# First pass of a two-layer graph network: VectorE's two edge-feature subtractions moved against the selection matrix

## The chip, the cores and the metric

The kernel runs on one core of a Trainium2 chip. The metric is the device time of one execution in microseconds (us). The kernel before the change takes 2666.28 us (median of three runs, 2665.19 to 2673.48).

## What is computed

There are 12500 nodes with 64 features and 212500 edges sorted by target node; each edge has 64 features of its own. The first layer, which the change touches, is cut here to what matters:

```python
h = relu(layernorm(x))
msg = h[src] + edge_feats                        # 212500 x 64
agg = segment_sum(msg, dst, num_segments=12500)
x = x + batchnorm(relu(agg @ W1 + b1) @ W2 + b2)
```

The second layer runs two graph convolutions over the same edges, without edge features, and a normalisation over the whole graph.

## The kernel before, in words

There are three passes over the edges. The first one adds up node rows and edge features (k = 0), the other two are the convolutions (k = 1, 2). Only the first pass is changed. In it the node rows h[src] reach their target nodes in two ways:

- **Windows.** 56 windows of 128 target nodes each go through a dense count matrix. For each window VectorE makes 26 one-hot tiles ("oh", L993), ScalarE makes as many partners ("ob", L1256), TensorE multiplies them into counts ("bld", L1132), ScalarE moves these out of PSUM ("evict", L1270), and TensorE applies the counts to the node table ("app", L1153, 98 matmuls a window). A finished count matrix of 1568 KB is stored to memory on ScalarE's DMA queue ("keep", L1276), 56 times in the pass.
- **Groups.** 167 groups of 1280 edges (the last has 20) cover all edges. SyncE loads a group's edge features, 320 KB ("edges", L1380), into one of two buffers. VectorE splits them into three parts of 16 bits by two subtractions ("rest1" and "rest2", both L1019). VectorE also makes the group's selection matrix ("S", L1003). TensorE multiplies the matrix with the three parts (L1170). For 73 of the 167 groups, spread evenly, it then adds gathered node rows (L1177); GpSimd issues ten indirect gathers for such a group (L1346), into one of four buffers. After that VectorE folds the result ("fold_q", L1026), TensorE turns it ("turn", L1244), and VectorE adds it to the accumulator ("add", L1055).

Every engine works through its list in order. The lists are not written by hand: `make_plan` (L61) gives each step a due time in abstract ticks, and each engine's list is its steps sorted by due time. A window takes 25 ticks, the first pass 1437 ticks, and groups are (1437 - 12) / 167 = 8.53 ticks apart. One oh falls due every 25 / 26 ticks. Only the order of a list is executed; the due times themselves are not waited for.

The waits that matter, by line:

- rest1 waits for its load; rest2 waits for rest1, on the same engine.
- S of group n waits until TensorE has finished group n - 2.
- fold_q of group n waits for TensorE's group n. The turn of group n waits for fold_q of n. TensorE's group n waits for S, for rest2 of n and for fold_q of n - 1.
- A bld waits for its oh; there are 6 oh buffers, so VectorE can be at most 6 ahead.
- The load of group n is issued once TensorE has finished group n - 2. In the first pass SyncE's list holds the 167 loads and nothing else.
- The gathers of a group wait for TensorE to finish the group four gathered groups earlier.

```python
# dve_pass, L1015 to L1019
dve.wait_ge(d_edg[e], (v // NEDGE + 1) * 16)          # rest1
...
dve.wait_ge(v_rest1, v + 1)                           # rest2
...
dve.tensor_tensor(ebuf(e, i + 1)[...], a, upper, ALU.subtract)
# sp_pass
sp.wait_ge(p_q, v - NEDGE + 1)
sp.dma_start(to[0:parts, 0:nt, 0:F], edge_g[g] ...).then_inc(d_edg[v % NEDGE], 16)
```

Of the kernel before, what the change touches and what calls it, by code (L numbers as in the profile page):

```python
# [38 lines left out]
NBANK = 2  # L39
TURN_GAP = 2.6  # L40
BASE_LEAD = 1.6
DENSE = (56, 68, 68)
RED = 2
MARGIN = 1024
# [16 lines left out]
def make_plan(k, D, built, groups, with_gather, at0, J, reach):  # L61
# [4 lines left out]
    pe, act, dve, sp, pool = [], [], [], [], []  # L66
# [14 lines left out]
    for q, (kind, w) in enumerate(seq):  # L81
        last = None
        if kind == "built":
            for i in range(NSUB):
                if k == 0:
                    t = q * NAP + i * NAP / NSUB + 0.1
                else:
                    t = start[q] - 3 * NAP + 2 + i * (3 * NAP - 11) / NSUB
# [16 lines left out]
    for n, g in enumerate(groups):  # L105
        t = first + n * (total - first - 3) / len(groups)
        if k == 2:
            t = min(first + n * (total - first - 9) / (len(groups) - 2), total - 4)
        pe.append((t, "grp", n))
        dve.append((t - 7.0, "S", n))  # L110
        if k == 0:
            sp.append((t - 12.5, "edges", n))
            dve.append((t - 5.2, "rest1", n))
            dve.append((t - 4.2, "rest2", n))
        dve.append((t + 2.4, "fold_q", n))
        use.append((t + 4.6, "grp", n))
    for q in range(D):
# [2 lines left out]
    turn, added, t = {}, [], -100.0  # L120
    for u, (due, kind, v) in enumerate(use):
        t = max(due, t + TURN_GAP)
        turn[kind, v] = u
        pe.append((t, "turn", u))
        if kind == "grp":
            dve.append((t + 2.1 - BASE_LEAD, "base", v))
        dve.append((t + 2.1, "add", u))
# [12 lines left out]
    t = -100.0  # L140
    if k == 0:
        for i, (u, c) in enumerate(done):
            t = max(added[u] + 0.5, t + (9 if i + 1 < len(done) else 3))
# [6 lines left out]
    else:  # L150
        for i, (u, c) in enumerate(done):
            t = max(added[u] + 0.5, t + (12 if i + 1 < len(done) else 4))
# [13 lines left out]
    if k < 2:  # L166
        t = start[D - 1] + NAP + 1.3
# [3 lines left out]
    if k == 1:  # L171
# [4 lines left out]
        t = 0.5  # L176
        for c in range(n_loops):
            t = 0.5 + 1.6 * c
# [3 lines left out]
    if k == 2:  # L182
        sp = [(t, kind, v) for t, kind, v in sp if kind != "fetch" or v >= 3]
        sp.append((start[D - 3] + NAP + 1.0, "xlast", 0))
    cutpos = {n: len([1 for e in ev if e[0] < EARLY]) for n, ev in (("pe", pe), ("act", act), ("dve", dve), ("sp", sp))}
    pe, act, dve, sp = ([(kind, v) for _, kind, v in sorted(e)] for e in (pe, act, dve, sp))
# [5 lines left out]
def bass_gnn_preln_kernel(nc, x, src, dst, edge, W01, b01, W02, b02, gamma, beta,  # L192
# [14 lines left out]
    assert CUTS[-1] == J and len(CUTS) == NCH + 1 and J % 2 == 0 and (J + AP_STEP - 1) // AP_STEP == NAP  # L207
    D0, D1 = DENSE[0], DENSE[1]
    assert D1 == DENSE[2] and RED < D0 < D1
    QG = [(PN * d * (E // NV) - MARGIN) // (P * NT) for d in DENSE]  # L210
    G0 = QG[0]
# [15 lines left out]
    with ExitStack() as ctx:  # L227
# [40 lines left out]
        X1g = arena[:, o_e:o_e + JF]  # L268
        end_slot = (first_slot[2] + DENSE[2]) % NA
        X1f = arena[:, o_A + end_slot * n_A:o_A + (end_slot + 2) * n_A]  # L270
# [646 lines left out]
        for k in range(3):  # L917
            built = (range(D0), range(D0 - RED, D1), ())[k]
            groups = (order0, with_gather[1], with_gather[2])[k]
            pl = make_plan(k, DENSE[k], built, groups, with_gather[k], at0, J, reach)  # L920
            pl["s0"] = first_slot[k]
            plans.append(pl)
            at0 = dict(b=at0["b"] + len(built) * NSUB, d0=at0["d0"] + pl["D"], f0=at0["f0"] + len(groups),
                       u0=at0["u0"] + len(pl["use"]), g0=at0["g0"] + len(pl["gats"]))
# [59 lines left out]
        def dve_pass(k, early=None):  # L984
            pl = plans[k]
            fe = FE if k == 0 else F
            for kind, v in half(pl, "dve", early):
# [105 lines left out]
                elif kind == "count":  # L1093
                    dve.wait_ge(v_fold, pl["d0"] + DENSE[k])
                    dve.tensor_reduce(mm[0:PN, 15:16], cnt[0:PN, 0:DENSE[k]], X, ALU.add).then_inc(v_chk, 1)
# [984 lines left out]
```

## Time and profile before

| what | value |
|---|---|
| median of three runs | 2666.28 us |
| the profiled execution's own time | 2666.62 us |
| span of the profiled execution | 2665.2 us |
| busy over the span: TensorE, VectorE, ScalarE, GpSimd | 89%, 57%, 49%, 71% |
| first pass, first load to last load issued | 108.6 to 1171.1 us |

"PE" is TensorE's matmul, "PEld" its weight load, "DVE" VectorE, "ACT" ScalarE, "POOL" GpSimd, "SP" SyncE, and "SPq" or "ACTq" the sequencer that issues a DMA. "x<-y" names what an instruction writes and reads. An idle time in brackets stands in front of the instruction that ended it, with what it waited for. "issue" is time in which the engine waited for nothing that the profile shows.

### The profile page before, as it was taken

Reading aid. Unit: us, or ns where it says so; the run is one execution under the profiler, and the core shown is the slowest. Engines: PE = TensorE matmul, PEld = TensorE weight load, DVE = VectorE, ACT = ScalarE, POOL = GpSimd, SP = SyncE. Lnnn points to the kernel's source line nnn. Section 1 sums busy time; section 2 is a strip of 40 time slices with the busy share of each in tenths; the row PEclk is TensorE's granted clock in tenths of the full one; section 3 lists DMA queues with packets and bytes.
Section 4 is the critical chain, followed back from the end, with each engine's and each line's share of the span. In section 5 each row is a group of like instructions: output and inputs, shape, how many; then the busy total and the mean of one; then the engine's idle time right before and its main releaser. Section 6 shows DMA issues by size and latency. Waiting matters only on the chain.

```text
span 2665.2 us, 65813 instructions
## 1 busy us (share of the span) xinstructions
PE 2375.4 (89%) x25565; PEld 2216.1 (83%) x25565; DVE 1512.6 (57%) x3844; ACT 1311.3 (49%) x3277; POOL 1901.7 (71%) x1825
## 2 busy tenths in 40 slices
PE   1299989999999999972999999999989999999996
PEld 0288868888888788762999999999989999999996
DVE  9898879989999889857243434344322222222223
ACT  7588878888988888865643434343300000000001
POOL 5777877777777778731777777777617777777773
PEclk9999999999999999995999999999999999999998
DMA  3466556666666565644656565656666666666663
GB/s 110 123 171 181 159 148 187 175 170 181 172 179 173 166 182 160 176 148 148 238 183 217 190 210 185 209 192 211 217 223 225 210 205 215 205 199 207 209 205 143
DMA packets 335243, 493.37 MB, mean 185 GB/s; under 512 B 275519, under 2 KB 278912, under 8 KB 309840
## 3 DMA queue, kind: packets, MB, share of 16 engines
q1 hardware_dynamic: 262960, 279.02, 32.3%
q0 software_dynamic: 57712, 89.59, 14.6%
q10 hardware_dynamic: 14256, 120.43, 11.9%
q8 instruction: 213, 3.49, 0.5%
q14 instruction: 102, 0.84, 0.1%
HBM read 355.63 MB, written 133.27 MB: 183 GB/s over the span
## 4 chain that ended last, share of the span: by engine, by line
POOL 39%; PE 36%; issue 12%; DVE 7%; DMA 3%; ACT 2%; DVEq 0%; ACTq 0%; POOLq 0%; SPq 0%
POOL arena L1346 39%; PE psum L1153 25%; PE psum L1132 3%; PE psum L1177 3%; PE psum L1170 1%; DMA arena<-in_edge_attr_dram 1%; DMA arena<-table,srcT 1%; PE psum L1107 1%; DVE arena L993 1%; ACT arena L1270 1%; DVE arena L1019 1%; ACT acc L1671 1%; DVE arena L859 0%; DMA arena<-counts 0%; PE psum L1194 0%
## 5 line engine op out<-in xcount | busy, mean ns | idle before, releaser
L1346 POOL DMA_INDIRECT arena<-table,srcT x1760 | 1822.8, 1036 | 630.1 <-issue 590.9
L1153 PE MATMUL psum<-arena 128*128 128x193 bf16 (+1 forms) x18816 | 1887.4, 248 | 27.9 <-DMA arena<-counts 21.0
L1153 PEld LDWEIGHTS psum<-arena 128*128 128x128 fp8e4 x18816 | 1639.3, 98 | 96.0 <-DMA arena<-counts 21.5
L1270 ACT ACTIVATE arena<-psum 128x490 uint16<-128x490 f32 (+1 forms) x910 | 632.3, 695 | 425.6 <-PE psum L1132 422.8
L1256 ACT ACTIVATE arena<-iota,modT 128x128 uint8<-128x128 f16 x1820 | 619.3, 392 | 10.8 <-DVE arena L1091 8.3
L993 DVE TENSOR_SCALAR arena<-iota,keyT,oddT 128x294 f16<-128x294 f16 x1820 | 588.4, 355 | 30.1 <-PE psum L1132 25.5
L1132 PE MATMUL psum<-arena 128*128 128x294 f16 x1820 | 518.1, 290 | 38.3 <-ACT arena L1270 16.1
L1328 ACT ACTIVATE cneg<-cst 128x1 f32<-128x1 f32 x25 | 5.1, 203 | 646.7 <-DVE arena L1080 646.7
L1003 DVE SCALAR_TENSOR_TENSOR arena<-relT,psum 128x960 bf16<-128x960 f16 x270 | 306.5, 1135 | 0.0
L1026 DVE TENSOR_REDUCE arena<-psum 96x65 f32<-96x195 f32 (+1 forms) x273 | 95.6, 350 | 347.8 <-PE psum L1177 336.7
L1019 DVE TENSOR_TENSOR arena<-arena 128x650 f32<-128x650 f32 x334 | 272.5, 816 | 9.9 <-DMA arena<-in_edge_attr_dram 9.9
L1132 PEld LDWEIGHTS psum<-arena 128*128 128x128 fp8e4 x1820 | 178.9, 98 | 95.9 <-DVE arena L993 56.8
L1177 PE MATMUL psum<-arena 128*96 128x192 bf16 (+1 forms) x1766 | 186.5, 253 | 55.5 <-DMA arena<-table,srcT 55.3
L1177 PEld LDWEIGHTS psum<-arena 128*96 128x96 bf16 (+1 forms) x1766 | 161.5, 126 | 61.9 <-DMA arena<-table,srcT 39.6
L1170 PE MATMUL psum<-arena 128*96 128x195 bf16 x1662 | 181.1, 255 | 0.0
L1036 DVE TENSOR_REDUCE arena<-psum 128x64 f32<-128x192 f32 x192 | 67.0, 349 | 197.3 <-PE psum L1153 197.3
L1170 PEld LDWEIGHTS psum<-arena 128*96 128x96 bf16 x1662 | 157.4, 123 | 2.4 <-issue 1.1
L1055 DVE SCALAR_TENSOR_TENSOR acc<-psum,acc 65x96 f32 (+1 forms) x273 | 66.6, 244 | 161.7 <-PE psum L1244 157.2
L1035 DVE COPY cnt<-psum 128x1 f32<-128x1 f32 x124 | 18.5, 149 | 170.2 <-PE psum L1153 170.1
L1060 DVE SCALAR_TENSOR_TENSOR acc<-psum,acc 64x128 f32<-64x128 f32 x192 | 53.7, 280 | 103.2 <-PE psum L1248 94.8
L1310 ACT CAST arena<-arena 128x256 bf16<-128x256 f32 (+1 forms) x25 | 9.9, 396 | 141.0 <-DVE arena L1076 141.0
L732 PE MATMUL psum<-identb,arena 128*128 128x128 bf16 x45 | 5.9, 310 | 81.7 <-DVE arena L710 72.0
(235 smaller groups left out, 991.0 us busy)
## 6 DMA issues: line engine op xcount, KB each, us to landing
arena<-counts SPq DMA_DIRECT2D x122, 1568.0 KB
counts<-arena ACTq DMA_DIRECT2D x70, 1568.0 KB
arena<-in_edge_attr_dram SPq DMA_DIRECT2D x166, 320.0 KB
arena<-table,srcT POOLq DMA_INDIRECT x1760
table<-arena SPq DMA_DIRECT2D x4, 1344.0 KB, 7.6
table<-arena ACTq DMA_DIRECT2D x24, 192.0 KB
table<-arena SPq DMA_DIRECT2D x4, 1008.0 KB, 8.4
arena<-in_x_dram SPq DMA_DIRECT2D x1, 3136.0 KB, 10.3
```

Of the source, the lines that this page charges most:

```text
L993: dve.tensor_scalar(oh(v % NOH), iota1[:, :], keyT[:, v:v + 1], oddT[:, v:v + 1], ALU.is_equal, ALU.mult).then_inc(v_oh, 1)
L1003: dve.scalar_tensor_tensor(out=S, in0=rel, scalar=0.0, in1=it, op0=ALU.add, op1=ALU.is_equal).then_inc(v_S, 1)
L1019: dve.tensor_tensor(ebuf(e, i + 1)[0:parts, 0:nt * FE], a, upper, ALU.subtract).then_inc(v_rest1 if i == 0 else v_rest2, 1)
L1026: dve.tensor_reduce(qbuf(n % 2)[:, 0:fe], ps_q.rearrange("p (s f) -> p f s", s=3)[:, 0:fe, :], X, ALU.add).then_inc(v_fq, 1)
L1036: dve.tensor_reduce(vbuf(n % 2)[0:PN, :], got[:, 0:3 * F].rearrange("p (s f) -> p f s", s=3), X, ALU.add).then_inc(v_fold, 1)
L1132: pe.matmul(to, ob(v % NOB).bitcast(FP8), oh(v % NOH), start=(side == 0), stop=(side == 1 or i == NSUB - 1), skip_group_check=True).then_i ...
L1153: last = pe.matmul(ps_v[n % 2][0:PN, 0:xc], A(slot)[0:PN, j, 0:PN], X[0:PN, j, 0:xc], start=(at == 0), stop=(at == J - 1))
L1170: last = pe.matmul(ps_q, S[0:parts, t, :], e3(v % NEDGE)[0:parts, t, :, :], start=(t == 0), stop=(t == nt - 1 and not gathered))
L1177: last = pe.matmul(to, S[0:parts, t, :], gbuf(slot)[0:parts, t, :].rearrange("p (s f) -> p s f", s=3), start=(k > 0 and t == 0), stop=(t = ...
L1256: act.activation(ob(v % NOB), iota1[:, 0:PN], ACT.Abs_reciprocal_sqrt, bias=modT[:, v:v + 1], scale=STEP).then_inc(a_ob, 1)
L1270: act.activation(A2(slot)[0:PN, :, i // 2 * NWORD:i // 2 * NWORD + n_w], ps_b[at % NBANK][0:PN, 0:n_w * J].rearrange("p (x j) -> p j x", j=J),
L1346: pool.indirect_dma_start(out=gbuf(slot)[0:parts, t, :], out_offset=None, in_=tables[k], in_offset=bass.IndirectOffsetOnAxis(ap=idx, axis= ...
```

## The change

The due times of the two subtractions become 0.02 ticks before and behind the selection matrix of their group. The due time of the load becomes 1.7 ticks earlier.

```diff
+APART = 0.02
...
         dve.append((t - 7.0, "S", n))
         if k == 0:
-            sp.append((t - 12.5, "edges", n))
-            dve.append((t - 5.2, "rest1", n))
-            dve.append((t - 4.2, "rest2", n))
+            sp.append((t - 14.2, "edges", n))
+            dve.append((t - 7.0 - APART, "rest1", n))
+            dve.append((t - 7.0 + APART, "rest2", n))
         dve.append((t + 2.4, "fold_q", n))
```

## Rows read from the trace of the kernel before

**Rows 1.** Page, chain that ended last, share of the span by engine
```profile
POOL 39%; PE 36%; issue 12%; DVE 7%; DMA 3%; ACT 2%; DVEq 0%; ACTq 0%; POOLq 0%; SPq 0%
```

**Rows 2.** Waits, 110 to 1180 us: us in total, times, longest us
```profile
POOL arena L1346 <- issue: 218.2, 716, 0.3
...
DVE arena L1026 <- PE psum L1177: 55.0, 37, 5.3
...
PE psum L1177 <- DMA arena<-table,srcT: 36.5, 14, 4.8
...
DVE arena L1019 <- DMA arena<-in_edge_attr_dram: 9.9, 11, 2.1
DVE arena L1026 <- PE psum L1170: 9.2, 11, 2.6
...
POOL arena L1346 <- PE psum L1170: 1.2, 4, 0.3
```

**Rows 3.** Groups of instructions, 110 to 1180 us: busy us, mean ns | idle before
```profile
L1346 POOL DMA_INDIRECT arena<-table,srcT x719 | 834.1, 1160 | 219.1 <-issue 217.6 <-PE psum L1170 1.2 <-PE psum L1177 0.3
...
L1019 DVE TENSOR_TENSOR arena<-arena 128x650 f32<-128x650 f32 x332 | 271.9, 819 | 9.9 <-DMA arena<-in_edge_attr_dram 9.9
```

**Rows 4.** Timeline, end of the pass: GpSimd's last gather, TensorE's last group
```profile
1163.75 0.89 POOL L1346 DMA_INDIRECT arena<-table,src_l  x1 [0.30 <-issue]
...
1179.48 0.38 PE L1170 MATMUL psum<-arena 10*96 10x195 bf16 x2
```

**Rows 5.** Timeline of VectorE, one group: start us, us
```profile
507.19 1.14 DVE L1003 SCALAR_TENSOR_TENSOR arena<-relT,psum 128x960 bf16<-128x960 f16 x1
508.25 0.34 DVE L993 TENSOR_SCALAR arena<-iota,keyT,oddT 128x294 f16<-128x294 f16 x1
508.52 0.34 DVE L1026 TENSOR_REDUCE arena<-psum 96x65 f32<-96x195 f32 x1
...
509.05 0.82 DVE L1019 TENSOR_TENSOR arena<-arena 128x650 f32<-128x650 f32 x1
509.80 0.34 DVE L993 TENSOR_SCALAR arena<-iota,keyT,oddT 128x294 f16<-128x294 f16 x1
510.07 0.82 DVE L1019 TENSOR_TENSOR arena<-arena 128x650 f32<-128x650 f32 x1
```

**Rows 6.** Timeline of GpSimd and of VectorE's subtractions beside it
```profile
513.70 0.94 POOL L1346 DMA_INDIRECT arena<-table,srcT  x1 [0.30 <-issue]
514.95 1.52 POOL L1346 DMA_INDIRECT arena<-table,srcT  x1 [0.30 <-issue]
516.77 1.54 POOL L1346 DMA_INDIRECT arena<-table,srcT  x1 [0.30 <-issue]
...
514.83 0.82 DVE L1019 TENSOR_TENSOR arena<-arena 128x650 f32<-128x650 f32 x1
...
515.84 0.82 DVE L1019 TENSOR_TENSOR arena<-arena 128x650 f32<-128x650 f32 x1
```

**Rows 7.** Timeline of all engines, 600 us on: a longer gather
```profile
604.96 0.82 DVE L1019 TENSOR_TENSOR arena<-arena 128x650 f32<-128x650 f32 x1
...
605.17 2.44 POOL L1346 DMA_INDIRECT arena<-table,srcT  x1 [0.30 <-issue]
...
605.98 0.82 DVE L1019 TENSOR_TENSOR arena<-arena 128x650 f32<-128x650 f32 x1
```

**Rows 8.** Timeline, 495 us on: a load, then VectorE's steps and TensorE's turn
```profile
495.71 12.22 SPq L1380 DMA_DIRECT2D arena<-in_edge_attr_dram  x3
...
500.82 1.13 DVE L1003 SCALAR_TENSOR_TENSOR arena<-relT,psum 128x960 bf16<-128x960 f16 x1
...
502.15 0.34 DVE L1026 TENSOR_REDUCE arena<-psum 96x65 f32<-96x195 f32 x1
...
503.58 0.25 PE L1244 MATMUL psum<-ident,arena 96*65 96x96 f32 x1
503.63 0.84 DVE L1019 TENSOR_TENSOR arena<-arena 128x650 f32<-128x650 f32 x1 [0.87 <-DMA arena<-in_edge_attr_dram]
```

**Rows 9.** DMA queues, 495.71 to 499.71 us: packets, MB, share (q10 stores, q1 loads)
```profile
q10 hardware_dynamic: 96, 1.00, 82.3%
q1 hardware_dynamic: 171, 0.04, 4.8%
```

**Rows 10.** DMA queues, 507.39 to 511.39 us: the same for a later load
```profile
q1 hardware_dynamic: 1296, 0.33, 36.9%
```

**Rows 11.** Timeline of ScalarE's queue, 490 us on: a store of counts
```profile
493.67 0.33 ACTq L1276 DMA_DIRECT2D counts<-arena  x1
```

## Prediction

> **What bounds the kernel now.** I read the chain of waits first, then the sums of waits for the first pass alone, then timelines of single groups. The chain names GpSimd (39%) ahead of TensorE (36%) [rows 1]. In the first pass GpSimd is the reason: it is busy 834.1 us with 719 gathers and idle 219.1 us, 0.3 us ahead of each, all of it issue [rows 3]. That is 1053 of the 1070 us of the window. It waited for a buffer for 1.2 us in all, four times, while TensorE waited 14 times, 36.5 us in sum, for gathered rows [rows 2]. So in this pass GpSimd runs its gathers back to back from start to end, and the pass is as long as they are. TensorE and VectorE keep up with little to spare: without those 36.5 us their own pace would be some 3% faster. At the end the last gather is issued by 1164.6 us and TensorE takes the last group at 1179.5 us [rows 4]; a faster VectorE could win a few us of this tail, no more. A slower gather stream, or a VectorE that costs TensorE more than 36.5 us, makes the pass longer.
>
> Two things in the timelines tell what a subtraction does to others. First, a gather takes 0.94 us where no subtraction is near; one that started at 514.95, 0.12 us into a subtraction that ended at 515.65, took 1.52 us and ended at 516.47, 0.82 us behind that end; the next began 0.30 us later [rows 6]. A gather that started inside rest1 and met rest2 as well took 2.44 us and ended at 607.61, 0.81 us behind the end of rest2 [rows 7]. So a gather needs something at its beginning that a running subtraction holds, and has 0.82 us to go once it gets it. The mean gather of the pass takes 1160 ns [rows 3], 0.22 us over the free one: 719 x 0.22 = 158 us of the pass. Second, rest1 waited for its load 11 times, 9.9 us in sum [rows 2]: the load is rarely late today, but not by much.
>
> The Trainium skill, page SBUF — State Buffer, section Who interferes with whom, infers that a subtraction of two tensors takes only the read interface which VectorE shares with GpSimd, and that writing a gather's descriptors needs only the write one; by that the gathers would not be held, the first term below would be nothing and the sum some 2693 us. The same section has a two-input instruction contend with a GpSimd instruction that reads SBUF, and the ends at 516.47 and 607.61 [rows 6, 7] go with this second sentence.
>
> **The change, part by part.** SyncE's list in the first pass holds the loads alone, in the same order as before, and each waits for TensorE's group n - 2. The earlier due time changes nothing: 0 us. TensorE's, ScalarE's and GpSimd's lists stay as they are. On VectorE, with groups 8.53 ticks apart, the order around a group is today S (-7.0), oh, fold_q of the group before (-6.1), oh, rest1 (-5.2), oh, rest2 (-4.2), as the rows of one group show [rows 5]. It becomes rest1, S, rest2, oh, fold_q, oh, oh. The work is the same; two oh and fold_q go behind both subtractions, a third oh behind rest2.
>
> *Term 1, the gathers.* A gather's beginning comes every 0.94 + 0.30 = 1.24 us, and a subtraction lasts 0.82 us [rows 5, 6]. So about 0.82 / 1.24 = two thirds of the first subtractions hold a gather. Today rest2 starts 1.02 us behind rest1 [rows 5], that is 0.20 us behind its end, and ends 1.02 us behind it. The held gather ends 0.82 us behind rest1, the next begins 0.30 us later, at 1.12 us: past rest2. One pair holds the stream once. In the new order S lies between. S starts 0.07 us ahead of the end of what precedes it and the next instruction 1.06 us after S's start (507.19 to 508.25) [rows 5], so rest2 runs from about 1.0 to 1.8 us behind the end of rest1. The next gather begins at 1.12 us, right inside, and is held about 0.6 us more. That is 167 x 2/3 x 0.6 = 66 us. Against it stands what rest2 costs today: where rest1 held nothing rest2 can (one pair in five or so, some 0.7 us: 23 us), and a gather that misses the gap between the two, as the 2.44 us one did, is freed by S. Bounds: below, those savings alone and no second hold, -30 us; above, every pair pays a second hold, 167 x 0.6 = 100 us. I take +40 us, near 66 - 23, as the spacing of 1.12 us against 1.0 to 1.8 us is fixed by durations that hardly vary.
>
> *Term 2, the loads.* rest1 now stands where S stood and waits for the load at the head of VectorE's queue. Behind it wait S, rest2, the oh's and fold_q of the group before; for the oh's wait TensorE's bld, for fold_q the turn. A load that has the DMA engines to itself is done within 4 us: 1296 packets went out in the 4 us after 507.39 [rows 10], and a load is 1280 of them. A load issued at 495.71, 2 us behind a store of counts at 493.67 [rows 11], sent 171 packets in its first 4 us, while the store moved 1.00 MB [rows 9]; rest1 started, freed by it, at 503.63, 7.9 us after the issue [rows 8]. S had started at 500.82, 5.1 us after the issue [rows 8]. There the new rest1 would have waited 2.8 us instead of 0.87. There are 56 stores, one for three loads, and 1.57 MB at 1.00 MB in 4 us take 6.3 us, a third of a window. So about a quarter of the 167 loads, 42, come late by 0 to 3 us, 1.5 us in the mean: 63 us of waits instead of 9.9, 53 us more. VectorE passes most of it on: after such a wait 0.75 + 1.06 + 0.75 us of block, an oh and fold_q precede the turn, which today comes 1.1 us behind fold_q's end (502.49 to 503.58) [rows 8]. Even a load in time moves fold_q by two subtractions, 1.5 us, so 0.4 us beyond that slack, unless fold_q was waiting for TensorE anyway; it was 48 times, 64.2 us [rows 2], and this wait is now filled with the subtractions. I put these two against each other at 0, with 167 x 0.4 = 67 us as the bound above and -36.5 us below. Cover for the 53 us: TensorE's 36.5 us of waits for gathers, and the 40 us by which these come later. If they are spread alike all 53 us is hidden; the waits come in bunches, so I leave a quarter: +13 us (0 to 53 us).
>
> Sum against the profiled execution's own 2666.62 us, 0.3 us above the median: 2666.6 + 40 + 13 = 2720 us. The later passes have no subtractions of edges and stay.
>
> **The rivals.**
> - *The gathers keep their pace, the loads decide*: term 1 is 0, and of the 53 us TensorE's 36.5 us cover half, so 2666 + 27 = 2693 us. For it: the 9.9 us of waits at today's place. Against: the ends of the two held gathers. It is what the inference of the Trainium skill's page would bring.
> - *Both add up*: the late loads fall where TensorE does not wait for gathers, and fold_q's 0.4 us count for half of the groups: 40 + 53 / 2 + 67 / 2 = +100 us at most; I take 2760 us. For it: TensorE's 14 waits leave long stretches without cover.
> - *No change*: neither the second hold nor the loads reach the pass, 2666 us. For it: 36.5 us of cover; late loads already cost little.
> - *Faster*: S keeps the two subtractions apart, so a gather held by rest1 is let go in S and the long ones of 2 us and more vanish. Place: GpSimd's stream; price -30 us, of which TensorE can follow 25 at most, as it then lacks the waits for gathers: 2640 us. It decides as soon as rest2 starts more than 1.12 us behind rest1's end, as the next gather then has its beginning behind it. Against it: the 1.0 us worked out above.
>
> **How the numbers follow.** About 8 us, 0.3%, can be told from no change. Chances: forecast (2720) 0.45, gathers keep their pace (2693) 0.15, both add up (2760) 0.20, no change 0.10, faster 0.10. Slower by over 0.3% is 0.45 + 0.15 + 0.20 = 0.80. The range takes in the three slower cases: from 2680, where half of the 27 us is left, to 2765.
>
> **What would show it.** Right: gathers of the first pass at a mean of about 1160 + 40 / 719 = 1216 ns; pairs of neighbouring gathers both held, the second ending 0.82 us behind rest2; waits of rest1 for its load near 63 us, about 40 times; the pass longer by some 50 us and the later ones not. Wrong: a mean gather below 1160 ns, or GpSimd waiting for buffers, which would make TensorE the bound; rest1's waits under 20 us would strike out term 2; fold_q still waiting over 60 us would mean that VectorE is further ahead than I think.

## The result and the profile after

The changed kernel takes 2731.6 us (median of ten runs, 2710.6 to 2741.8) against 2668.0 us (2662.8 to 2673.5) in the same comparison: a ratio of 1.0229 [1.0202, 1.0255], 64 us more. The rows below are of an execution of 2726.3 us with a span of 2725.0 us. Every line number in its rows is one higher than before.

The groups of instructions of the first pass (110 to 1240 us; busy us, mean ns | idle before) and its waits (us in total, times, longest us) show that the bound has changed hands:

```profile
L1347 POOL DMA_INDIRECT arena<-table,srcT x719 | 829.0, 1153 | 248.7 <-issue 214.5 <-PE psum L1178 33.3 <-PE psum L1171 0.9
...
L1020 DVE TENSOR_TENSOR arena<-arena 128x650 f32<-128x650 f32 x332 | 274.4, 826 | 102.8 <-DMA arena<-in_edge_attr_dram 102.5
```
```profile
POOL arena L1347 <- issue: 215.1, 706, 0.3
...
DVE arena L1020 <- DMA arena<-in_edge_attr_dram: 102.5, 53, 5.3
...
PE psum L1245 <- DVE arena L1027: 98.3, 57, 4.3
...
POOL arena L1347 <- PE psum L1178: 33.3, 12, 8.1
...
DVE arena L1027 <- PE psum L1178: 5.5, 11, 2.5
...
DVE arena L1027 <- PE psum L1171: 1.4, 2, 0.9
```

Three things stand out beside [rows 2, 3]. The mean gather did not grow: 1160 ns before, 1153 ns now. GpSimd now waits 33.3 us for buffers, where it waited 1.2 us. And TensorE has a new wait, 98.3 us, for fold_q ahead of the turn, while its 36.5 us of waits for gathered rows are gone. 98.3 - 36.5 = 61.8 us, close to the 64 us measured, but not the whole account: TensorE's other waits fell by 17 us in sum, its matmuls were busy 13 us longer, and together that is the 58 us by which the pass grew in the two profiled executions. The chain that ended last says the same in one line; GpSimd had 39% of it [rows 1]:

```profile
PE 47%; POOL 18%; DMA 12%; DVE 12%; issue 9%; ACT 3%; DVEq 1%; SPq 0%; POOLq 0%; ACTq 0%
```

A timeline of all engines of the kernel after, 507 us on (start us, us, ..., in brackets the idle time before), shows both mechanisms in one group:

```profile
508.64 35.34 SPq L1381 DMA_DIRECT2D arena<-in_edge_attr_dram  x6
...
516.74 0.84 DVE L1020 TENSOR_TENSOR arena<-arena 128x650 f32<-128x650 f32 x1 [3.19 <-DMA arena<-in_edge_attr_dram]
...
517.16 1.23 POOL L1347 DMA_INDIRECT arena<-table,srcT  x1 [0.30 <-issue]
...
517.49 1.15 DVE L1004 SCALAR_TENSOR_TENSOR arena<-relT,psum 128x960 bf16<-128x960 f16 x1
...
518.56 0.83 DVE L1020 TENSOR_TENSOR arena<-arena 128x650 f32<-128x650 f32 x1
...
518.70 1.50 POOL L1347 DMA_INDIRECT arena<-table,srcT  x1 [0.30 <-issue]
...
519.57 0.35 DVE L1027 TENSOR_REDUCE arena<-psum 96x65 f32<-96x195 f32 x1
...
520.06 0.39 PE L1245 MATMUL psum<-ident,arena 96*65 96x96 f32 x1 [3.20 <-DVE arena L1027]
```

- *The late load.* The load is issued at 508.64 and rest1 can start at 516.74, 8.1 us later. VectorE stands still for 3.19 us; S, rest2, an oh and fold_q follow; and the turn, which waits for fold_q, starts after 3.20 us of idle TensorE. Here VectorE's wait goes to TensorE whole.
- *The second hold.* The gather at 517.16 ends at 518.39, 0.81 us behind rest1's end (517.58). The next begins at 518.70, 1.12 us behind that end and inside rest2, and ends at 520.20, again 0.81 us behind rest2 (519.39). Over the pass, in 87 of the 166 full groups a gather ended 0.78 to 0.85 us behind each of the two subtractions; before, in 8 (counted from the timelines). But gathers of over 2 us as in [rows 7] fell from 28 to 5.

Why the load is late stands in the DMA queues of its first 4 us, 508.64 to 512.64 (packets, MB, share). It is the pattern of [rows 9], with the store of counts (q10) beside the load (q1):

```profile
q10 hardware_dynamic: 112, 1.20, 76.5%
q1 hardware_dynamic: 195, 0.05, 5.5%
```

The last load is issued at 1226.6 us instead of 1171.1, 55 us later, so nearly all of the 60 us between the two profiled executions lies in the first pass.

### The profile page after: what moved, and what is told of

Same layout as the page of the kernel before. It is cut to its first block, busy times and chain, and to the rows that moved or that the text cites. A ratio compares the mean times of both kernels' runs of the same rounds, so it can differ in the third digit from the quotient of the medians.

```text
span 2725.0 us, 65813 instructions
## 1 busy us (share of the span) xinstructions
PE 2392.1 (88%) x25565; PEld 2231.7 (82%) x25565; DVE 1518.8 (56%) x3844; ACT 1317.9 (48%) x3277; POOL 1897.8 (70%) x1825
## 3 DMA queue, kind: packets, MB, share of 16 engines
q10 hardware_dynamic: 14256, 120.43, 11.6%
## 4 chain that ended last, share of the span: by engine, by line
PE 47%; POOL 18%; DMA 12%; DVE 12%; issue 9%; ACT 3%; DVEq 1%; SPq 0%; POOLq 0%; ACTq 0%
PE psum L1154 29%; POOL arena L1347 18%; DMA arena<-in_edge_attr_dram 11%; PE psum L1133 5%; PE psum L1171 4%; DVE arena L1020 3%; PE psum L1178 3%; DVE arena L994 2%; PE psum L1108 1%; PE psum L1245 1%; PE psum L1191 1%; PE psum L1195 1%; ACT arena L1271 1%; DVE arena L1027 1%; DVEq L1041 1%
## 5 line engine op out<-in xcount | busy, mean ns | idle before, releaser
L1257 ACT ACTIVATE arena<-iota,modT 128x128 uint8<-128x128 f16 x1820 | 617.4, 390 | 11.1 <-DVE arena L1092 8.3
L994 DVE TENSOR_SCALAR arena<-iota,keyT,oddT 128x294 f16<-128x294 f16 x1820 | 569.0, 355 | 41.1 <-PE psum L1133 34.3
L1020 DVE TENSOR_TENSOR arena<-arena 128x650 f32<-128x650 f32 x334 | 274.9, 823 | 102.8 <-DMA arena<-in_edge_attr_dram 102.5
L1171 PE MATMUL psum<-arena 128*96 128x195 bf16 x1662 | 188.6, 262 | 0.0
L1171 PEld LDWEIGHTS psum<-arena 128*96 128x96 bf16 x1662 | 167.4, 128 | 1.8 <-issue 0.3
L1245 PE MATMUL psum<-ident,arena 96*65 96x96 f32 (+1 forms) x273 | 69.8, 256 | 99.2 <-DVE arena L1027 98.3
L1245 PEld LDWEIGHTS psum<-ident,arena 96*65 96x65 f32 (+1 forms) x273 | 35.0, 128 | 117.7 <-issue 101.9
```

The source lines that it names most:

```text
L994: dve.tensor_scalar(oh(v % NOH), iota1[:, :], keyT[:, v:v + 1], oddT[:, v:v + 1], ALU.is_equal, ALU.mult).then_inc(v_oh, 1)
L1020: dve.tensor_tensor(ebuf(e, i + 1)[0:parts, 0:nt * FE], a, upper, ALU.subtract).then_inc(v_rest1 if i == 0 else v_rest2, 1)
L1171: last = pe.matmul(ps_q, S[0:parts, t, :], e3(v % NEDGE)[0:parts, t, :, :], start=(t == 0), stop=(t == nt - 1 and not gathered))
L1245: pe.transpose(ps_g[0:fe, 0:W], qbuf(m % 2)[:, 0:fe], ident[0:W, 0:W]).then_inc(p_win, 1)
L1257: act.activation(ob(v % NOB), iota1[:, 0:PN], ACT.Abs_reciprocal_sqrt, bias=modT[:, v:v + 1], scale=STEP).then_inc(a_ob, 1)
```

## The experiments

The theory, called *loads*: late loads are waited for at the head of VectorE's queue with fold_q behind them, and TensorE's turn pays. The rivals are *gathers*, the second hold, and *block*, VectorE's two subtractions and S in one piece ahead of fold_q and the oh's, whatever the load does. Ratios are to the kernel before, which took 2668 to 2669 us beside all of these; with 95% intervals. Waits and groups are those of the first pass.

**e1_block_late: the block behind fold_q, as late as rest1 stood before.**
```diff
-        dve.append((t - 7.0, "S", n))
+        dve.append((t - (5.2 if k == 0 else 7.0), "S", n))
...
-            dve.append((t - 7.0 - APART, "rest1", n))
-            dve.append((t - 7.0 + APART, "rest2", n))
+            dve.append((t - 5.2 - APART, "rest1", n))
+            dve.append((t - 5.2 + APART, "rest2", n))
```


> The block rest1, S, rest2 is kept whole, but stands 1.8 ticks later, behind fold_q of the group before. Theory loads (the added time comes from loads that VectorE waits for at the head of its queue, with fold_q behind them): rest1 asks for its load at today's old place, so its waits fall from 102.5 us to 10 to 20 us, TensorE's waits for fold_q at the turn from 98.3 us to under 15 us, and the time is 2660 to 2680 us. Theory block (an unbroken 2.6 us without a one-hot tile starves TensorE): waits of TensorE for one-hot tiles grow and the time stays over 2700 us. Theory gathers (rest2 holds a second gather): the order of rest1, S, rest2 is the same, so if that decided, the time would stay over 2700 us.

2700.9 us, 1.0141 [1.0109, 1.0172]. Group and waits of this run:
```profile
L1347 POOL DMA_INDIRECT arena<-table,srcT x719 | 865.3, 1204 | 219.1 <-issue 218.8 <-PE psum L1178 0.3
```
```profile
DVE arena L1027 <- PE psum L1178: 81.5, 68, 5.0
...
PE psum L1178 <- DMA arena<-table,srcT: 14.6, 7, 3.6
...
DVE arena L1020 <- DMA arena<-in_edge_attr_dram: 12.7, 13, 2.1
```
The waits for loads are down to 12.7 us and TensorE's wait for fold_q is gone, yet 32 us of loss stay: *loads* alone had called for 2660 to 2680 us. GpSimd is the bound again, with no waits for buffers, and its gathers and idle time add up to 865.3 + 219.1 = 1084 us, 31 us more than the 1053 us before [rows 3]. That is the forecast's first term with few late loads beside it. Not all of it is the second hold that was worked out: 32 gathers of over 2 us, all begun in rest2, stayed held behind its end, beside the oh tiles there. TensorE's waits for oh tiles ahead of its matmuls grew too (11.3 to 52.0 us), but the pass is as long as the gathers.

**e2_after_3buf, and e4_before_3buf as its control: three buffers for the edge features, so that each load is issued a group earlier.** Room for the third comes from the first pass's fourth gather buffer, so the pass has three of those.
```diff
-NEDGE = 2
+NEDGE = 3
+SLOTS = (3, 4, 4)
...
-                if i >= NSLOT:
-                    pool.wait_ge(p_q, pl["f0"] + pl["gats"][i - NSLOT] + 1)
+                if i >= SLOTS[k]:
+                    pool.wait_ge(p_q, pl["f0"] + pl["gats"][i - SLOTS[k]] + 1)
```


> The changed kernel with three edge buffers instead of two, so that a load is issued one group (some 6.3 us) earlier; the room comes from the first pass's fourth gather buffer. Theory loads: rest1's waits fall from 102.5 us to under 5 us and the time to 2660 to 2685 us, as the late loads were nearly all. Theory fold_q (two subtractions ahead of fold_q delay the turn even where the load is in time): TensorE's waits for fold_q stay over 40 us and the time over 2695 us. Theory gathers: the mean gather stays near 1153 ns, and GpSimd again sets the pass.

> The kernel before with three edge buffers. Its rest1 waited 9.9 us in all, and its pass is as long as the gathers: no change within 0.3%, 2660 to 2672 us; if the third buffer itself or the missing gather buffer costs something, it shows here, over 2675 us.

e2: 2691.7 us, 1.0092 [1.0063, 1.0122]. e4: 2674.0 us, 1.003 [1.001, 1.0051], 2 us above the range expected of it. Groups and waits of e2, then the group of e4:
```profile
L1349 POOL DMA_INDIRECT arena<-table,srcT x719 | 867.9, 1207 | 219.1 <-issue 217.3 <-PE psum L1180 0.9 <-PE psum L1173 0.9
```
```profile
PE psum L1247 <- DVE arena L1029: 11.6, 28, 0.9
...
PE psum L1135 <- DVE arena L996: 5.8, 15, 0.9
...
DVE arena L1022 <- DMA arena<-in_edge_attr_dram: 2.2, 1, 2.2
```
```profile
L1348 POOL DMA_INDIRECT arena<-table,srcT x719 | 842.6, 1172 | 219.1 <-issue 218.8 <-PE psum L1172 0.3
```
With the loads in time, 40 of the 64 us come back although the order on VectorE is that of the changed kernel. The turn's wait falls from 98.3 to 11.6 us: that is what the place of fold_q costs when no load is late. The block stands whole in e2, and TensorE's waits for oh tiles ahead of its matmuls are 5.8 us, so *block* is not what makes the changed kernel longer. What stays, 18 us over e4, is the gathers again: 867.9 - 842.6 = 25 us. So both costs are real, and in the changed kernel the larger hides the smaller.

**e7_quarter_stores: the other way to have loads in time. Each store of counts goes out in four quarters, 6.25 ticks apart.**
```diff
-            act.append((last + 2.5, "keep", q))
+            for i in range(4):
+                act.append((last + 2.5 + 6.25 * i, "keep", (q, i)))
```


> The changed kernel, each store of counts cut into four parts 6.25 ticks apart. Theory store (a load is late because a 1568 KB store runs beside it): no load is held for more than the some 1.6 us of a part, rest1's waits fall from 102.5 us to under 40 us, the time to 2685 to 2705 us, where the gathers then bound it. If loads are late for another reason, the waits stay over 80 us and the time over 2715 us.

2670.8 us, 1.0016 [0.9996, 1.0036]. Waits and group:
```profile
DVE arena L1021 <- DMA arena<-in_edge_attr_dram: 23.0, 34, 2.4
...
PE psum L1246 <- DVE arena L1028: 20.8, 34, 1.6
```
```profile
L1350 POOL DMA_INDIRECT arena<-table,srcT x719 | 841.8, 1171 | 219.1 <-issue 218.2 <-PE psum L1172 0.9
```
The bytes, the buffers and VectorE's list are those of the changed kernel; only the stores come in smaller pieces. The waits for loads fall from 102.5 to 23.0 us and 61 of the 64 us return. That names the cause of the late loads: the 1568 KB store beside them. It is more than expected, since the mean gather is 1171 ns here and not the 1207 ns of e2; why these two differ stays open. GpSimd, which waits 0.9 us for buffers here, is the bound again, 8 us over the kernel before.

**e9_fold_ahead: fold_q just ahead of the block, to free the turn from the load.**
```diff
-        dve.append((t + 2.4, "fold_q", n))
+        dve.append((t + (1.45 if k == 0 else 2.4), "fold_q", n))
```


> The changed kernel with fold_q of the group before just ahead of rest1, S, rest2, so that a late load no longer stands in front of it; the loads are asked for where the changed kernel asks. Theory loads through fold_q: TensorE's waits for fold_q at the turn fall from 98.3 us to under 15 us and, as the one-hot tiles in stock cover part of a late load, the time falls to 2690 to 2715 us with rest1's waits still 60 us or more. Rival (the late load stops the one-hot tiles just as well): the waits move to the one-hot tiles and the time stays at 2720 us or more.

2736.5 us, 1.026 [1.0235, 1.0286], not the gain that *loads* wanted. Waits from 110 to 1230 us, some 10 us short of the end of the pass:
```profile
PE psum L1133 <- DVE arena L994: 119.3, 137, 2.0
DVE arena L1027 <- PE psum L1178: 103.9, 71, 2.8
...
DVE arena L1027 <- PE psum L1171: 51.9, 74, 2.8
...
DVE arena L1020 <- DMA arena<-in_edge_attr_dram: 13.7, 13, 2.1
```
VectorE now stands at fold_q for TensorE's group (103.9 + 51.9 = 156 us), starts the block late, and TensorE runs out of oh tiles (119.3 us). The later block finds its load there, so this run does not test the late load; it shows only what a fold_q that comes too early costs.

**e3_rest1_only: rest1 ahead of S, rest2 at its place of before. e8_rest2_later: the kernel before, with rest2 two ticks later.**
```diff
-            dve.append((t - 7.0 + APART, "rest2", n))
+            dve.append((t - 4.2, "rest2", n))
```
```diff
-            dve.append((t - 4.2, "rest2", n))
+            dve.append((t - 2.2, "rest2", n))
```


> Only rest1 is moved ahead of S; rest2 stays at its old due time, behind fold_q. Theory loads: rest1 waits as in the changed kernel, 80 to 110 us, and fold_q still stands behind it, 0.8 us less late; the time is 2700 to 2725 us. Theory fold_q position: half of the added time goes, 2690 to 2700 us. Theory gathers (rest2 behind S holds a second gather): rest2 is 4 to 5 instructions away, the second hold at a fixed distance goes, and the time is that of before.

> The kernel before with rest2 two ticks later, so that about three one-hot tiles lie between the subtractions instead of one. Loads, S and fold_q keep their places. Theory gathers (rest2 running 1.1 us behind the end of rest1 holds the next gather): rest2 then runs from some 0.7 to 1.5 us behind rest1's end, the mean gather rises from 1160 to 1185 to 1210 ns and the time to 2680 to 2705 us. If S itself holds the gathers, or the block does, the time stays within 0.3% of before.

e3: 2691.1 us, 1.011 [1.0074, 1.0145]; rest1 waits 79.0 us, the turn 57.5 us, the mean gather is 1176 ns. One subtraction fewer ahead of fold_q, and the turn's wait falls by 41 us while the load's falls by 24 us. The time is the one that had been given to the place of fold_q. But GpSimd waits 1.2 us for buffers, so its gathers, 11 us longer than before in sum, bound this kernel too, and the run does not separate the two. e8: 2683.0 us, 1.0061 [1.004, 1.0083]; loads are waited for as before (11.1 us), and GpSimd's row carries the whole loss, 848.9 - 834.1 = 15 us:
```profile
L1346 POOL DMA_INDIRECT arena<-table,srcT x719 | 848.9, 1181 | 219.1 <-issue 217.6 <-PE psum L1170 1.5
```
So moving rest2 out of the shadow of the gather that rest1 holds makes the pass longer without anything else being moved; both subtractions have a held gather in 43 groups, where it was 8.

**e5_s_first: S, rest1, rest2, with nothing between the two. e6_s_first_3buf: the same with three buffers.**
```diff
-            dve.append((t - 7.0 - APART, "rest1", n))
-            dve.append((t - 7.0 + APART, "rest2", n))
+            dve.append((t - 7.0 + APART, "rest1", n))
+            dve.append((t - 7.0 + 2 * APART, "rest2", n))
```


> The changed kernel with S, rest1, rest2 instead of rest1, S, rest2; two edge buffers. rest1 asks for its load 1.1 us later, and nothing lies between the subtractions. Theory loads: rest1's waits fall from 102.5 us to 45 to 65 us and the time to 2690 to 2710 us. Theory gathers: without S between them the second hold goes, the mean gather is 1150 to 1175 ns.

> S, rest1, rest2 in a row with three edge buffers, so that no load is late. Theory gathers: what the three-buffer kernel with rest1, S, rest2 took over its control (some 18 us, 1207 against 1172 ns a gather) came from S between the subtractions; here the mean gather is 1160 to 1180 ns and the time that of the control, 2668 to 2680 us. Theory block (the unbroken row or fold_q behind it costs by itself): the time stays at 2687 us or more with gathers near 1175 ns.

e5: 2668.3 us, 1.0005 [0.9986, 1.0024]. e6: 2625.7 us, 0.9845 [0.9805, 0.9885]. Groups of e5 and e6, then the waits of e5:
```profile
L1347 POOL DMA_INDIRECT arena<-table,srcT x719 | 761.8, 1060 | 256.2 <-issue 214.5 <-PE psum L1178 40.7 <-PE psum L1171 0.9
```
```profile
L1349 POOL DMA_INDIRECT arena<-table,srcT x719 | 777.0, 1081 | 219.1 <-issue 218.5 <-PE psum L1173 0.3 <-PE psum L1180 0.3
```
```profile
PE psum L1245 <- DVE arena L1027: 56.8, 64, 2.9
...
DVE arena L1020 <- DMA arena<-in_edge_attr_dram: 42.7, 33, 2.7
```
The mean gather is 1060 ns, 100 ns under before: 72 us of GpSimd's time. e5 cannot use it, since TensorE still waits 56.8 us at the turn for a fold_q behind late loads; with three buffers that wait is 18.6 us, and the kernel takes 42 us less than before. Both runs were faster than expected: the theories had counted on a mean gather near the 1160 ns of before.

**e10_adjacent_old: the kernel before with one number changed, so that rest2 stands directly behind rest1. e11_adjacent_old_3buf: with three buffers.**
```diff
-            dve.append((t - 4.2, "rest2", n))
+            dve.append((t - 5.18, "rest2", n))
```


> The kernel before with rest2 directly behind rest1, both at the old place, nothing else moved. Theory gathers (a subtraction holds a gather that begins in it; what stands between the two decides how often and how long): the mean gather falls from 1160 to 1060 to 1090 ns as in the kernel with S, rest1, rest2, rest1's waits stay near 10 us, and the time falls to 2625 to 2650 us, where TensorE bounds the pass. Rival (the lower gather time came from a slower pass): the mean gather stays near 1160 ns and the time within 0.3% of before.

> The same with three edge buffers. Theory: at the old place the loads cost only some 10 us of VectorE's waits, so the third buffer wins 0 to 8 us over the same kernel with two, 2620 to 2645 us, and the kernel with S, rest1, rest2 and three buffers (2625.72 us) is no better than it by 0.3%.

e10: 2641.0 us, 0.9897 [0.987, 0.9924]. e11: 2631.0 us, 0.9859 [0.9832, 0.9886]. The group of e10:
```profile
L1346 POOL DMA_INDIRECT arena<-table,srcT x719 | 772.7, 1075 | 222.8 <-issue 216.0 <-PE psum L1177 4.9 <-PE psum L1170 1.8
```
Its mean gather is 1075 ns and the loads are waited for 9.5 us, as before. It wins 27 us of the 61 us that GpSimd was freed of; then TensorE is the bound, and GpSimd waits a little for its buffers. The third buffer wins 10 us more, where 0 to 8 us were expected. e6 has the lowest time of all, 0.2% under e11, and their intervals overlap.

## Why the prediction was right or wrong

**The bound before**: right. e1 and e8, in which the gathers are longer and the loads hardly later than before, lost about what the gathers gained, 31 and 15 us on GpSimd's row; e10 wins by making them shorter.

**Term 1, the gathers, +40 us**: the second hold was right, the size of the term was wrong, and in the changed kernel it is not on the path. The spacing of 1.12 us against 1.0 to 1.8 us came out as worked out, and the second hold with it (87 groups). But the mean gather was 1153 ns and not 1216 ns. The step that was mis-sized is what the old order costs. The time of the gathers beyond the 0.945 us of a free one, sorted by what ran while each was held, shows it. Held by rest2 and not by rest1: 18 us before, 77 us after, 59 us more where 66 - 23 = 43 us were worked out. Held from rest1 through the oh to rest2: 41 us before, nothing after; this is what S frees, and the text named it, with the 2.44 us gather, without a number. Held by rest1 alone 10 us less, by neither 14 us less. In sum 59 - 65, some 5 us less: two changes of about 60 us cancelled. And the gathers of an engine that waits for buffers 33.3 us do not set the pass: both signs of this that the prediction had listed under wrong, a mean below 1160 ns and GpSimd waiting for buffers, appeared, and TensorE is the bound. Where they do, the term reads +31 (e1), +25 (e2 against e4) and +8 us (e7): under the 40, inside the bounds.

The inference of the Trainium skill's page SBUF — State Buffer, section Who interferes with whom, that such a subtraction leaves descriptor generation alone, does not carry over to these gathers: they end 0.81 us behind both subtractions in the timeline after. The section's sentence on two SBUF inputs agrees, since a gather reads its row numbers, srcT, from SBUF.

**Term 2, the loads, +13 us**: the mechanism and its chain (rest1, S, rest2, oh, fold_q, turn) were right, and the size was the main error. The waits are 102.5 us, 53 times, where 63 us, 42 times, were worked out. And three quarters of the waits were to be hidden under TensorE's waits for gathers, with 40 us of later gathers as further cover. That cover went: the gathers did not come later, so all of TensorE's 36.5 us were used up and 61.8 us showed. Take the late loads away, by a third buffer (e2) or by smaller stores (e7), and 40 and 61 of the 64 us go with them.

**fold_q's place, put at 0**: near. e2, without late loads, has 11.6 us of it. The text set it against fold_q's own waits of 64.2 us; these fell to 5.5 + 1.4 = 6.9 us, as the forecast that the subtractions would fill them said. That this filling also brings VectorE to the next load sooner, and so lengthens the load's waits, is argued and not shown.

**The rivals.** The gathers keep their pace and the loads decide: closest in kind, since the gathers' mean hardly moved and the loads decided. But the gathers are held, and the mean stayed because the long ones went; and the price of 27 us let the 36.5 us of cover take half of 53 us of waits, where 98.3 us were to be covered. Both add up (2760): 28 us too long, and wrong in kind. Faster: its mechanism, that the long gathers vanish when S stands between, is half of what happened; on GpSimd it cancelled the second hold, and the late loads decided.

**The number.** 2720 us against 2731.6 us, in the range of 2680 to 2765. The two terms came to 53 us, the measurement to 64 us, but as 0 + 62 and not as 40 + 13. That the total came so close is luck: one term was 40 us too high, the other some 50 us too low.

## What to carry to other kernels

When two costs act on engines that wait for each other, the larger one hides the smaller: give the sum as the larger, and ask of each cover whether it is still there once the other term is wrong. Before an instruction that waits for a DMA is moved to the head of a queue, look at what is queued behind it and at which large transfers run beside that DMA; an earlier issue (another buffer) and smaller stores were the mends here. The two subtractions that hold GpSimd did best directly behind each other (e5, e6, e10, e11): the gather that the first one held is let go at its end, and runs beside the second.

## What the runs showed of the hardware

A gather that begins with rest1 is let go at rest1's end even when rest2 follows at once. In the timeline of e5 it ends at 508.37; rest1, the first of the two in the row, ends at 507.55, 0.82 us earlier, and the next gather begins at 508.67, past rest2's end at 508.42:

```profile
506.73 1.69 DVE L1020 TENSOR_TENSOR arena<-arena 128x650 f32<-128x650 f32 x2
506.73 1.64 POOL L1347 DMA_INDIRECT arena<-table,srcT  x1 [0.30 <-issue]
...
508.67 0.95 POOL L1347 DMA_INDIRECT arena<-table,srcT  x1 [0.31 <-issue]
```

With nothing between the two subtractions, gathers of over 2 us are few: none in e5, one in e6, four each in e10 and e11. With an oh between them there were 28 before, 20 of them held by rest1 and rest2 alike, as the one of [rows 7]. With S between them no gather was held by both, in any run. The length of the gap does not explain this: in e8 it is 0.84 us in the median, mostly oh tiles, and 20 gathers were still held through both. What follows a subtraction decides. In the timelines of all thirteen kernels, of the gathers that began inside a subtraction, 1 of 491 was held past its end where S followed at once, none of 304 where the other subtraction did, and 310 of 1285 where an oh did. The gathers of over 2 us that are left with S between (5 after the change, 32 in e1, 44 in e3) were held by one subtraction and, nearly all, by oh tiles ahead of it or behind it.

An oh can hold a gather with no subtraction near. In the timeline of before, this gather of 1.42 us had only oh tiles beside its beginning:

```profile
959.00 0.91 DVE L993 TENSOR_SCALAR arena<-iota,keyT,oddT 128x294 f16<-128x294 f16 x3
...
959.16 1.42 POOL L1346 DMA_INDIRECT arena<-table,srcT  x1 [0.30 <-issue]
```

The same section of the Trainium skill's page SBUF — State Buffer says that a tensor_scalar, which the oh is, can take the port pair that GpSimd shares for its whole length. These holds go with it. Why an oh holds some gathers and lets most of them go stays open.

A load of 320 KB with no store ahead of it is done within 4 us [rows 10], with the gathers' 0.12 MB beside it; beside a store of 1568 KB on another queue it took 8.1 us to release rest1 (508.64 to 516.74), and cutting the store in four spaced quarters took 80 of 102.5 us off the waits.
